# Dense groups in a graph kernel: from two buffers to a pipeline over three slots with rings of four

**Profiler page.** How to read it: one execution, slowest core, us unless ns; L and a number is a source line. 1 busy time by engine, 2 the same in 40 slices (tenths; PEclk the granted TensorE clock), 3 DMA queues, 4 the chain that set the end, 5 groups by cost and what they waited for, 6 DMA issues and landing times. The chain is left out here.

```text
span 5450.1 us, 69662 instructions
## 1 busy us (share of the span) xinstructions
PE 2734.6 (50%) x12793; PEld 1769.3 (32%) x12793; DVE 3633.0 (67%) x13264; ACT 2186.8 (40%) x4741; POOL 3182.4 (58%) x3077
## 2 busy tenths in 40 slices
PE   0000000077788687555554888888833377771111
PEld 0000000044455454333332444444422255551111
DVE  6767655466788787555554888888857677763333
ACT  0000000055566566333333666666645466651111
POOL 5676526655555454777775443433246577767776
PEclk9855555599999999777776999999955599995555
DMA  4565131022466788666663444443435555552222
GB/s 72 104 125 106 9 9 3 14 72 75 119 168 167 139 161 150 126 120 122 116 123 79 114 109 107 115 109 107 96 92 158 134 166 168 167 153 77 83 86 71
DMA packets 865338, 584.89 MB, mean 107 GB/s; under 512 B 191758, under 2 KB 776045, under 8 KB 865224
## 3 DMA queue, kind: packets, MB, share of 16 engines
q1 hardware_dynamic: 545578, 390.64, 24.9%
q0 software_dynamic: 118400, 140.40, 15.8%
q10 hardware_dynamic: 201296, 53.20, 6.3%
HBM read 377.65 MB, written 264.73 MB: 118 GB/s over the span
## 5 line engine op out<-in xcount | busy, mean ns | idle before, releaser
L1555 POOL DMA_INDIRECT b_rows<-node_ext,b_stage x400 | 407.3, 1018 | 583.2 <-POOLq L78 459.3
L1221 POOL DMA_INDIRECT h_rows<-e_rows,h_stage x400 | 407.0, 1017 | 249.0 <-POOLq L78 112.9
L344 PE MATMUL ps_dh<-dxT,w1s 128*128 128x512 f32 x784 | 445.7, 697 | 88.0 <-PEq L78 87.9
L353 PE MATMUL ps_do<-w2s,dh 128*128 128x128 f32 x3136 | 406.2, 283 | 0.0
L1237 POOL DMA_INDIRECT node_ext<-h_outr,h_stage_add x200 | 319.0, 1595 | 132.7 <-POOLq L78 80.8
L353 PEld LDWEIGHTS ps_do<-w2s,dh 128*128 128x128 f32 x3136 | 368.8, 193 | 48.0 <-issue 48.0
L331 ACT ACTIVATE dh<-ps_dh,b1s 128x512 f32<-128x512 f32 x392 | 267.8, 686 | 194.3 <-ACTq L78 193.9
L320 ACT ACTIVATE dn<-dx,db,dr 128x128 f32<-128x128 f32 x784 | 322.4, 481 | 22.9 <-ACTq L78 22.4
L1471 POOL DMA_INDIRECT m_got<-layer_rows,m_stage x200 | 199.6, 998 | 204.7 <-DVE m_stage L1458 118.8
L545 POOL DMA_INDIRECT rec_src<-rb_moved,rb_stage x200 | 198.6, 993 | 193.4 <-POOLq L78 135.6
L1221 POOL DMA_INDIRECT h_rows<-node_ext,h_stage x200 | 200.0, 1000 | 158.9 <-POOLq L78 94.7
(11 more groups left out here) (404 smaller groups left out, 9010.4 us busy)
## 6 DMA issues: line engine op xcount, KB each, us to landing
dx<-in_x SPq DMA_DIRECT2D x196, 256.0 KB
out<-dy SPq DMA_DIRECT2D x196, 256.0 KB, 2.1
node_ext<-in_x ACTq DMA_DIRECT2D x50, 1000.0 KB, 8.5
e_rows<-h_outr SPq DMA_DIRECT2D x100, 256.0 KB
h_keep<-keep_src SPq DMA_DIRECT2D x150, 128.0 KB
h_e1r<-e_rows SPq DMA_DIRECT2D x50, 256.0 KB, 4.4
h_e2r<-e_rows SPq DMA_DIRECT2D x50, 256.0 KB, 5.5
layer_rows<-b_normal SPq DMA_DIRECT2D x50, 256.0 KB
```

The source lines that it names most:

```text
L344: nc.tensor.matmul(ps_dh[c][:], w1s[:, c * D:(c + 1) * D], dxT[s][:], start=True, stop=True)\
L353: last = nc.tensor.matmul(ps_do[:, j * P:(j + 1) * P], dh[s][:, c, j * P:(j + 1) * P], w2s[:, c, :], start=False, stop=(j == TG - 1 and c ...
L1221: gp.indirect_dma_start(rows[s][:, j, :], None, table, bass.IndirectOffsetOnAxis(ap=stage[s][:, j:j + 1], axis=0), bounds_check=bound, oob ...
L1555: gp.indirect_dma_start(rows[par][:, k, j, :], None, node_ext[0:N], bass.IndirectOffsetOnAxis(ap=stage[par][:, k, j:j + 1], axis=0), bound ...
```

**Starting point.**

| What | before |
|---|---|
| device time, median of 3 | 5404.38 us (5399.7 to 5408.49) |
| the profiled execution's own time | 5451.77 us |
| its span in the profile | 5450.1 us |
| PE busy | 2734.6 us (50%) |
| DVE (VectorE) busy | 3633.0 us (67%) |
| ACT (ScalarE) busy | 2186.8 us (40%) |
| POOL (GpSimd) busy | 3182.4 us (58%) |
| table phase, first scatter | at 1065.2 us |
| first hop, first gather | at 1420.4 us |
| second hop, first gather | at 1790.9 us |
| last hop, first add into the table | at 2202.7 us |
| last hop, last add into the table | at 2897.2 us |

**Reference program.**

```python
x = _layernorm(x + _L0_gnn_ref(x, src, dst, edge_weight))   # three hops of a weighted segment sum
x = _layernorm(x + _L1_gnn_ref(x, node_type, edge_type, src, dst, W_kqv, W_a, rel_pri, rel_att))
x = _layernorm(x + _L2_gnn_ref(x, src, dst))
x = _layernorm(x + _L3_gnn_ref(x, edge_index, W1, b1, W2, b2))
# _L3: h = relu(gcn(x, W1, b1)); gcn(h, W2, b2); a node without edges: relu(x @ W1 + b1) @ W2 + b2
```

**Change tried.**

`dx`, `dn` and `dy` and their semaphores become rings of four. In slot k VectorE takes the first statistics of group k+3, the sum of group k and the second norm of group k-1. ScalarE norms group k+2 and makes relu of group k+1. TensorE runs the second matmul of group k, the first of group k+1 and the transposes of group k+2. The load of group k+5 is issued in slot k. In the hops the scan moves behind the dense work of VectorE, and the last hop gets one slot more for group 195's second norm. The loops hold two bodies (four slots) so that a ring place is a constant, and the bodies unrolled around them are 3 ahead and 2 behind in the table phase, 0 and 3 in the hops (VectorE and ScalarE of the last hop: 2 and 3).

```diff
+RING = 4
+        dx, dn, dy = [[sb(main, f"{n}{r}", [P, TG, D]) for r in range(RING)] for n in ("dx", "dn", "dy")]
+        def d_load(sp, g):
+            if not g.among(NGROUPS):
+                return
+            if not isinstance(g.number, int) or g.number >= RING:
+                sp.wait_ge(d_normed, g.number - (RING - 1))
+            sp.dma_start(dx[g.ring][:], node_rows(x, g.number)).then_inc(d_loaded[g.ring], 16)
...
+        def dense_dve(dve, ch, now):
+            V = nc.vector
+            new, old = now.ahead(3), now.ahead(-1)
+            is_new, is_now, is_old = [g.among(NGROUPS) for g in (new, now, old)]
+            a, b, c = new.half, now.half, old.half
+            if is_new:
+                dve.wait_ge(d_loaded[new.ring], 16 * new.lap + 16)
                 for j in range(TG):
+                    last = V.bn_stats(dst1[a][:, j, :], dx[new.ring][:, j, :])
+                stats1 = ch.mark(last)
+            if is_now:
+                take(dve, d_summed)
+                dve.wait_ge(d_stored[now.ring], 16 * now.lap + 16)
+                added = ch.mark(V.tensor_tensor(dy[now.ring][:], ps_do[:].rearrange("p (j f) -> p j f", j=TG),
+                                                dn[now.ring][:], ALU.add))
+            if is_new:
+                ch.until(stats1)
                 for j in range(TG):
+                    last = V.bn_aggr(dmv1[a][:, j, :], dst1[a][:, j, :])
                 last.then_inc(d_var1, 1)
+            if is_now:
+                ch.until(added)
+                V.nop().then_inc(d_taken, 1)
+                for j in range(TG):
+                    last = V.bn_stats(dst2[b][:, j, :], dy[now.ring][:, j, :])
+                stats2 = ch.mark(last)
+            if is_old:
+                take(dve, d_std2)
+                second = ch.mark(V.reciprocal(dr2[c][:], dsd2[c][:]))
+            if is_now:
+                ch.until(stats2)
+                for j in range(TG):
+                    last = V.bn_aggr(dmv2[b][:, j, :], dst2[b][:, j, :])
+                last.then_inc(d_var2, 1)
...
+            if is_new:
                 take(dve, d_std1)
+                first = ch.mark(V.reciprocal(dr1[a][:], dsd1[a][:]))
...
+        def dense_sp(sp, now):
+            d_load(sp, now.ahead(5))
+            d_store(sp, now.ahead(-1))
+
+        def dense_act(act, now):
+            new, mid, old = now.ahead(3), now.ahead(2), now.ahead(-1)
+            if old.among(NGROUPS):
+                d_root2(act, old.half)
+            if mid.among(NGROUPS):
+                d_norm1(act, mid)
+            if new.among(NGROUPS):
+                d_root1(act, new.half)
+            if now.ahead(1).among(NGROUPS):
+                d_hid(act, now.ahead(1).half)
+            if mid.among(NGROUPS):
+                d_copy(act, mid.half)
+
+        def dense_pe(pe, now):
+            nxt, mid = now.ahead(1), now.ahead(2)
+            if now.among(NGROUPS):
+                d_second(pe, now.half)
+            if nxt.among(NGROUPS):
+                d_first(pe, nxt.half)
+            if mid.among(NGROUPS):
+                d_turn(pe, mid)
...
+                        def both(i, o, s, now, behind):
+                            if behind:
+                                front(i + o, 1 - s)
+                            dense_dve(dve, ch, now)
+                            if behind:
+                                scan(i + o, 1 - s)
...
+                        if last_hop:
+                            dense_dve(dve, ch, Group(0, NGROUPS))
...
+                        def both(i, o, s, now, behind):
+                            dense_pe(pe, now)
                             if behind:
+                                front(1 - s)
```

More of the change, by code:

```diff
@@ L78, in take, with __init__, ahead, among @@
     eng.sem_inc(sem, -n)
+class Group:
+    def __init__(self, laps, rest):
+        self.laps, self.rest = laps, rest
+        self.number = laps * RING + rest
+        self.ring, self.half, self.lap = rest % RING, rest % 2, laps + rest // RING
+    def ahead(self, n):
+        return Group(self.laps, self.rest + n)
+    def among(self, count):
+        return not isinstance(self.number, int) or 0 <= self.number < count
 def gnn_kernel(nc, x, src, dst, etype, weight, ntype, w_kqv, w_a, rel_pri, rel_att, w1, b1, w2, b2, out):
@@ L189, in gnn_kernel @@
         local = [sb(main, f"local{n}", [P, NT]) for n in range(2)]
-        dx = two(sb, main, "dx", [P, TG, D])
-        dn = two(sb, main, "dn", [P, TG, D])
+        dx, dn, dy = [[sb(main, f"{n}{r}", [P, TG, D]) for r in range(RING)] for n in ("dx", "dn", "dy")]
         dxT = two(sb, main, "dxT", [P, GE])
         dh = two(sb, main, "dh", [P, 2, GE])
-        dy = two(sb, main, "dy", [P, TG, D])
         dst1 = two(sb, main, "dst1", [P, TG, 6])
@@ L206, in gnn_kernel @@
         db2 = two(sb, main, "db2", [P, TG])
-        d_loaded = two(sem, main, "d_loaded")
-        d_stored = two(sem, main, "d_stored")
-        (d_var1, d_std1, d_affine1, d_normed, d_free, d_turned, d_copied, d_hidden, d_relu, d_summed, d_taken,
+        d_loaded, d_stored = [[sem(main, f"{n}{r}") for r in range(RING)] for n in ("d_loaded", "d_stored")]
+        (d_var1, d_std1, d_affine1, d_normed, d_turned, d_copied, d_hidden, d_relu, d_summed, d_taken,
          d_var2, d_std2, d_out) = [sem(main, f"d_{n}") for n in (
-            "var1", "std1", "affine1", "normed", "free", "turned", "copied", "hidden", "relu", "summed",
+            "var1", "std1", "affine1", "normed", "turned", "copied", "hidden", "relu", "summed",
             "taken", "var2", "std2", "out")]
@@ L220, in node_rows @@
             return v.rearrange("(p j) f -> p j f", j=TG)
[L222 to L250, removed]
-                for j in range(TG):
[L252 to L259, removed]
+        def d_load(sp, g):
[4 more added lines that the diff above has]
+            sp.dma_start(dx[g.ring][:], node_rows(x, g.number)).then_inc(d_loaded[g.ring], 16)
@@ new lines, in d_store @@
+        def d_store(sp, g):
+            if g.among(NGROUPS):
+                take(sp, d_out)
+                if isinstance(g.number, int) and g.number == NGROUPS - 1:
+                    sp.wait_ge(d_stored[g.ahead(-1).ring], 16 * g.ahead(-1).lap + 32)
+                sp.dma_start(node_rows(out, g.number), dy[g.ring][:]).then_inc(d_stored[g.ring], 16)
+        def dense_dve(dve, ch, now):
[5 more added lines that the diff above has]
+                dve.wait_ge(d_loaded[new.ring], 16 * new.lap + 16)
+                for j in range(TG):
+                    last = V.bn_stats(dst1[a][:, j, :], dx[new.ring][:, j, :])
[7 more added lines that the diff above has]
+                ch.until(stats1)
@@ L260, in dense_dve_a @@
                 for j in range(TG):
-                    last = nc.vector.bn_aggr(dmv1[s][:, j, :], dst1[s][:, j, :])
+                    last = V.bn_aggr(dmv1[a][:, j, :], dst1[a][:, j, :])
                 last.then_inc(d_var1, 1)
[L263 to L273, removed]
@@ L275, in dense_dve_b @@
-        def dense_dve_b(dve, ch, s, more=2):
-            if more > 1:
-                take(dve, d_std1)
[L279 to L282, removed]
-                ch.until(first)
[L284 to L304, removed]
+            if is_now:
[4 more added lines that the diff above has]
+                stats2 = ch.mark(last)
@@ new lines, in dense_dve @@
+            if is_old:
[6 more added lines that the diff above has]
+                last.then_inc(d_var2, 1)
+            if is_old:
+                ch.until(second)
+                second = ch.mark(V.scalar_tensor_tensor(out=db2[c][:], in0=dmv2[c][:, :, 0], scalar=-1.0,
+                                                        in1=dr2[c][:], op0=ALU.mult, op1=ALU.mult))
@@ new lines, in dense_dve @@
+            if is_new:
+                take(dve, d_std1)
+                first = ch.mark(V.reciprocal(dr1[a][:], dsd1[a][:]))
+            if is_old:
+                ch.until(second)
+                for j in range(TG):
+                    last = V.tensor_scalar(dy[old.ring][:, j, :], dy[old.ring][:, j, :], dr2[c][:, j:j + 1],
+                                           db2[c][:, j:j + 1], ALU.mult, ALU.add)
+                last.then_inc(d_out, 1)
+            if is_new:
+                ch.until(first)
+                V.scalar_tensor_tensor(out=db1[a][:], in0=dmv1[a][:, :, 0], scalar=-1.0, in1=dr1[a][:],
+                                       op0=ALU.mult, op1=ALU.mult).then_inc(d_affine1, 1)
@@ L315, in d_root2, with d_norm1 @@
                 .then_inc(d_std2, 1)
-        def d_norm1(act, s):
+        def d_norm1(act, g):
             take(act, d_affine1)
+            s = g.half
             for j in range(TG):
-                last = nc.scalar.activation(dn[s][:, j, :], dx[s][:, j, :], ACT.Identity, bias=db1[s][:, j:j + 1],
-                                            scale=dr1[s][:, j:j + 1])
```

(148 more changed lines are left out.)

**Estimate beforehand.** No engine was full in the table phase, where one group's chain closed on itself; VectorE, DMA and POOL were to hold the three hops. 60 + 22 + 25 + 17 - 7 = 117 us off gave 5287 us, between 5240 and 5340.

**After the run.** Change in run time: -2.6%.

The changed kernel takes 5260.16 us, median of 4 runs (5258.73 to 5263.03), against 5403.88 us before: a ratio of 0.9735, 95% interval 0.9718 to 0.9751. It is faster by 143.7 us.

What follows compares the result with a forecast made beforehand.

Steps and rivals of the forecast that it cites:

- Table phase, 6.9 to 5.6 us a slot, 60 us: Table phase: norm, turn and copy run earlier, TensorE's 1.48 us gap shrinks to some 0.15; 60 us off over 46 slots.
- A longer ramp and one more slot at the end, 7 us lost: Pipeline's start and end: a longer ramp and one extra slot were to cost some 7 us.
- First hop 22 us, from VectorE's waits alone: First hop: no dense instruction is removed, only VectorE's waits go; 7.0 to 6.6 us a slot, 22 us over 50 slots.
- Second hop 25 us, down to 6.8 us a slot, held by DMA: Second hop: VectorE has 6.2 of 7.3 us a slot, DMA some 6.4; falls to 6.8, 25 us off.
- Last hop 17 us, a quarter of POOL's idle time: Last hop: POOL bounds it, 544 of 600 us; a quarter of the 56 idle comes back, some 17 us over the hop.
- Slower by a lost clock: First three phases: denser matmuls cost TensorE its full clock, down to 0.74; about 5520 us; chance of slower 0.04.

Runs made afterwards that it cites:

- second profile of before: The kernel before, unchanged, profiled once more on one chip with the changed kernel: 5412.78 us.

**Why the prediction was right, and where its sum was off.**

The prediction was 5287 us, faster by 117; the kernel takes 5260 us, faster by 143.7. Direction and bounds held, and the terms for the three hops came out near their size, the first hop's partly by luck. One term was too small and one had the wrong sign: the table phase, and the start of its pipeline. These two errors, 11 and 18 us, account for the 27 us by which the sum was short; the three hops together gave some 5 us less than forecast.

The main cause is that two waits went, each in its own phases. In the table phase one group's transposes, copy and first matmul formed a chain with the group ahead of it: TensorE had 1.48 us in each slot from the end of a second matmul to the next first one, in which it ran the transposes and then stood idle 0.87 us for the copy. With norm, turn and copy two slots ahead, a slot fell from 6.9 to 5.35 us; with that move alone the phase took 290.3 us against 338.9 with both moves undone and the rings of four kept. In the hops VectorE waited 0.5 us a slot for ScalarE's second root; with the second norm moved a slot later, and the scan with it, these waits were gone and the three hops took 17.6, 6.3 and 19.9 us less. With norm, turn and copy ahead and the scan in place in both kernels, the later second norm took 40.8, 20.3 and 14.9 us off the hops; 10.4 and 11.9 us of the first two are what the first move by itself had cost there. Taken without the other, the first move gained 34 us of 5438 and the second, with the scan, 51, both over the kernel with rings alone, which itself gained 24.

Point by point:

- *Table phase, 6.9 to 5.6 us a slot, 60 us.* The mechanism was right but for the norm, which was said to come about only in TensorE's gap. It had ended before the gap began, at 1208.60 + 1.65 = 1210.25 us against 1210.55; transposes and copy filled the gap:

```profile
1208.60 1.65 ACT L320 ACTIVATE dn<-dx,db,dr 128x128 f32<-128x128 f32 x4 [0.49 <-ACTq L78]
...
1210.55 0.63 PE L338 MATMUL ps_dt<-ident,dn 128*128 128x128 f32 x4
...
1211.30 0.60 ACT L326 ACTIVATE dxT<-ps_dt 128x512 f32<-128x512 f32 x1 [1.06 <-ACTq L78]
```

  The size was too small: 83.1 us on the profiles. The forecast was a slot of 5.6 us, with 0.15 us left between the second matmul and the next first one. A slot came to 5.35 us, as the first matmul starts 0.16 us before the modelled end of the second; 46 slots times 1.54 us are 71 us, 11 more than forecast.
- *A longer ramp and one more slot at the end, 7 us lost.* This step failed: the ramp became shorter. The first store came 43.7 us after the first scatter before and 32.5 after, 11.2 us won, which with the 71 us of the slots makes 82 of the 83.1. The slot at the end cost nothing that can be seen: the last store lies 9.9 us ahead of the last add before and 7.9 after. The stores, before and then after:

```profile
L228 SPq DMA_DIRECT2D out<-dy x196: 332/355/374, 1087.7 to 2855.2; - x196
```

```profile
L250 SPq DMA_DIRECT2D out<-dy x196: 332/356/377, 1075.8 to 2714.0; - x196
```

  The timeline of before shows what I had not read:

```profile
1081.60 0.69 DVE L256 TENSOR_TENSOR dy<-ps_do,dn 128x512 f32<-128x512 f32 x1 [8.02 <-DVEq L78]
...
1084.27 0.97 POOL L952 DMA_INDIRECT node_ext<-tp_moved,tp_stage  x1 [9.91 <-POOLq L78]
```

  The first two groups only began behind four slots of scatters; VectorE then waited 8.02 us in one go for the first sum, and POOL's scatters, staged behind it, stood still for 9.91 us. In the changed kernel the first statistics are taken three slots ahead of the first sum, and the start overlaps the scatters. The kernel with both moves undone has the short ramp too (32.4 us), so it comes with the new start and not with the depth.
- *First hop 22 us, from VectorE's waits alone.* The size held, 22.6 us, but not all of it came from there. What VectorE waits for in 200 us of the first hop, before and then after:

```profile
DVE dr L281 <- DVEq L78: 14.0, 28, 0.5
DVE dmv L272 <- DVE h_sums L1328: 6.7, 28, 0.2
```

```profile
DVE h_scaled L1298 <- DVEq L72: 10.5, 15, 0.9
DVE h_scaled L1298 <- DVE h_sums L1313: 6.6, 15, 0.4
```

  20.7 us in 28.5 slots became 17.1 in 30, so 0.73 us a slot became 0.57, and a slot went from 7.02 to 6.67 us where 6.6 was forecast. From the hop's first gather to its last that gives 17.7 us (341.8 and 324.1): VectorE's idle time fell by 11.7 us, and its busy time by 6.0 with the same instructions, for a reason that stays open. The other 4.9 us came between the last gather and the next hop's first, which the forecast did not count, so its 22 us was met partly by luck. VectorE is busy 183 us of the 200, but that is no floor: with the scan put back to its old place it waited 10.9 us and the 200 us held 31 slots.
- *Second hop 25 us, down to 6.8 us a slot, held by DMA.* Right: 20.6 us, 6.78 us a slot, and DMA went from 0.84 in the second profile of before to 0.98. Some 8.7 us of it came with the rings alone, by a run on another chip with DMA at 0.96.
- *Last hop 17 us, a quarter of POOL's idle time.* The size was right, 16.2 us; the quarter was a guess, with no row behind it. POOL's waits ahead of the adds, in 600 us of the hop, fell so:

```profile
POOL node_ext L1237 <- POOLq L78: 64.9, 27, 8.2
```

```profile
POOL node_ext L1227 <- POOLq L79: 50.0, 22, 7.4
```

  The later second norm gives it: with that move and the scan's alone the hop took 673.8 us, as in the change, against 693.7 with both moves undone and 688.4 with only norm, turn and copy earlier.
- *Slower by a lost clock.* It did not come: 1.00 in the table phase and 0.94 to 0.98 in the first two hops, over two profiles of the change.

My own theory for the experiments, that either move alone would bring little and both together much, fell. The moves do help each other (34 + 51 = 85 us alone, 127 together, with the scan at its old place), but each has its own phases. In the hops the first move by itself even cost 17 us over the three. In the first hop, which lost 10.4, the wait for the second root stayed at 0.5 us a slot, and VectorE waited ahead of the scan as well, 9.2 us in 12 slots, each in or right behind 10 us in which the clock was under 1.00; a slot at 1.00 lasted 7.05 us with and without the move. For the second hop, which lost 11.9, this was not followed.

The Trainium skill's page "Perfetto Trace Analysis", section "Optimization Strategy", says that a kernel can have regimes with different most contended engines, and that within one you look at the gaps of the engine in question and at the semaphore that ends them. The trace agrees: TensorE's 0.87 us of idle ahead of each first matmul in the table phase, VectorE's 0.5 us wait in the next two, GpSimd's waits ahead of the adds in the last. The same section says that the same gap repeating can mean too few buffers. Here that was a small part: four buffers alone, with the orders as before, gave 0.48%.

**What to carry to other kernels.**

When no engine is full, follow one item from an instruction to the next that waits for it until you are back at the same instruction of the next item; if that path takes the whole period, the order of each engine's list has closed a chain. Taking stages an item or two ahead opened it here, where more buffers alone did not. Do it for each phase by itself, since a move that opens the chain of one phase can cost in another until that phase's own wait is gone. And read the start of a pipeline in the timeline before you price it: a start that is done in one go can hold up everything staged behind it.

**What the runs showed of the hardware that was not expected.**

With norm, turn and copy two slots ahead, the granted clock of TensorE in 200 us of the first hop was 0.98 in the change and 0.93 with that move alone, so part of the time at 1.2 GHz and the rest at 2.4, though TensorE was busy 163 us of 200 in both; with the second norm's move alone it was 1.00 at 167 us busy. In the change it cost nothing that can be seen: 120 gathers in 200 us at 0.98 as at 1.00 with the second norm's move alone, with the same waits of VectorE in both. With norm, turn and copy alone ahead it cost most of the 10.4 us that the first hop lost: where the clock fell, a second matmul took 2.54 us for 2.05, after 1.67 us of idle as in the slots ahead of it, the first matmul behind it 3.12 us for 1.88, and the scan waited 0.83 us for what followed on TensorE.

With the orders of before but the rings, the transposes of the table phase started 1.74 us after the norm's start (1.65 us long), against 1.95 before. Before, TensorE took the semaphore of that wait down and sent a signal of its own ahead of the transposes; with the rings it waits for a count and sends none. That this is the reason is a reading of the two lists: no run changed it alone. A slot lasted 6.72 us against 6.89, some 8 us over 46 slots of the 18.6 that the rings gained in the table phase; the start that was shorter by 11.3 us (32.4 against 43.7) makes the rest.
